# Banded attention layers: unpadded queries, and scores of two heads in row groups of 64

**Trace summary.** The page is one execution under the profiler, slowest core; times in us unless marked ns, Lnnn a source line. Parts: engine busy times, 40 slices in busy tenths (PEclk is TensorE's granted clock), DMA queues, the critical chain, the costliest instruction groups (busy, mean ns, idle before and its releaser), DMA issues. The chain is left out here.

```text
span 3375.8 us, 43633 instructions
## 1 busy us (share of the span) xinstructions
PE 2927.7 (87%) x15334; PEld 1346.2 (40%) x15334; DVE 2063.5 (61%) x3754; ACT 1739.2 (52%) x3498; POOL 367.0 (11%) x307
## 2 busy tenths in 40 slices
PE   6546999999997898988865699999999999969999
PEld 3211223322222373364322445545455454434444
DVE  4455999999953863964453376676666765733222
ACT  4304666666673563554432365575665755732222
POOL 0220000000002520520000201011010010004000
PEclk8757999999998998998887799999999999989999
DMA  0251020000001001100012211011010110034000
GB/s 21 74 58 20 1 26 4 1 1 1 1 1 46 26 2 42 34 2 7 10 61 62 51 26 38 1 39 30 10 38 9 30 38 1 1 101 75 0 0 13
DMA packets 70460, 84.68 MB, mean 25 GB/s; under 512 B 13242, under 2 KB 55652, under 8 KB 69732
## 3 DMA queue, kind: packets, MB, share of 16 engines
q1 hardware_dynamic: 64932, 74.56, 10.4%
q10 hardware_dynamic: 5312, 7.34, 0.7%
HBM read 52.23 MB, written 4.26 MB: 17 GB/s over the span
## 5 line engine op out<-in xcount | busy, mean ns | idle before, releaser
L897 ACT ACTIVATE probs_t<-psum 128x1024 f32<-128x1024 f32 x512 | 497.9, 1021 | 337.4 <-PE psum L878 337.2
L921 DVE TENSOR_REDUCE tops<-psum 128x1 f32<-128x512 f32 x960 | 606.8, 684 | 92.9 <-PE psum L851 89.3
L1845 ACT ACTIVATE probs<-psum,neg_max,unscale_l3a 128x512 f32<-128x512 f32 (+3 forms) x640 | 452.2, 713 | 114.1 <-DVE neg_max L1891 112.3
L1882 DVE TENSOR_REDUCE tops<-psum 128x1 f32<-128x512 f32 (+2 forms) x576 | 351.3, 619 | 164.7 <-PE psum L1736 161.7
L1763 PE MATMUL psum<-mats,probs 128*128 128x128 f32 x2176 | 335.1, 278 | 14.1 <-ACT probs L1845 4.9
L851 PE MATMUL psum<-ks_l1a,qs_l1a 96*128 96x512 bf16 x960 | 334.3, 388 | 3.7 <-DVE tops L921 3.7
L878 PE MATMUL psum<-qs_l1a,ks_l1a 99*128 99x512 bf16 x1024 | 305.0, 380 | 32.6 <-DMA qs_l1a<-max_pieces 31.8
L1763 PEld LDWEIGHTS psum<-mats,probs 128*128 128x128 f32 x2176 | 253.4, 141 | 178.0 <-issue 61.3
L1711 PE MATMUL psum<-probs_t,scratch 128*64 128x512 f32 (+3 forms) x1280 | 313.3, 555 | 4.9 <-ACT probs_t L1859 3.9
L867 PE MATMUL psum<-probs_t,scratch 128*32 128x512 f32 x2048 | 272.7, 605 | 0.6 <-ACT probs_t L897 0.6
L1732 PE MATMUL psum<-scratch,q_parts 128*128 128x512 f16 (+3 forms) x640 | 225.3, 352 | 52.2 <-ACT probs L1845 35.7
(11 more groups left out here) (348 smaller groups left out, 4475.4 us busy)
## 6 DMA issues: line engine op xcount, KB each, us to landing
xpos<-in_const_xpos SPq DMA_DIRECT2D x8, 1024.0 KB, 6.7
q_parts<-halves SPq DMA_DIRECT2D x128, 64.0 KB
scratch<-halves SPq DMA_DIRECT2D x128, 64.0 KB
k_low<-halves SPq DMA_DIRECT2D x128, 64.0 KB
xe_l3f<-combine_dram SPq DMA_DIRECT2D x4, 2048.0 KB, 14.6
qs_l1a<-pieces_dram SPq DMA_DIRECT2D x36, 128.0 KB
ks_l1a<-pieces_dram SPq DMA_DIRECT2D x36, 128.0 KB
w_l2f<-in_L_ffn_w ACTq DMA_DIRECT2D x2, 2048.0 KB, 11.2
```

The lines of the kernel that those rows point to most:

```text
L897: act.activation(probs_t[:, n % 4, :], k.psum[:, 2 * CH * (n % 2):2 * CH * (n % 2) + 2 * CH], ACT.Exp, scale=8.0 ** -0.5).then_inc(exped, 1)
L921: dve.tensor_reduce(tops[:, b % 2, m // NC, m % NC:m % NC + 1], ring_bank(e), AX.X, ALU.max)\
L1845: act.activation(probs[:, b % 2, n % 4, CH * j:CH * j + w], k.bank(c % S_BANKS, w), ACT.Exp, scale=unscale[:, h:h + 1], bias=neg_max[:, n ...
L1882: dve.tensor_reduce(tops[:, n % 2, j:j + 1], bank, AX.X, ALU.max).then_inc(part_max, 1)
```

**Timings so far.**

- time, median of 3 runs (lowest to highest): 3374.54 us (3373.56 to 3378.91)
- the profiled execution: own time, span: 3377.6 us, 3375.8 us
- mean granted clock of TensorE over the span: 0.935
- busy share of the span: PE, DVE, ACT, POOL: 87%, 61%, 52%, 11%
- the two layers with banded attention in the span: about 1056 to 1561 us
- VectorE's wait for the first scores of a layer (L1227): 5.05 us and 5.89 us
- busy PE, DVE, ACT in 1210 to 1240 us (steady attention tiles): 29.23, 19.53, 19.38 us; granted clock 1.00

**Reference program.**

```python
def rotary_xpos(q, k):
    ...
    q = q * cos * scale + rotate_half(q) * sin * scale
    k = k * cos / scale + rotate_half(k) * sin / scale
    return (q, k)

def local_attention(q, k, v):
    b, h, n, d = q.shape
    w = n // WINDOW
    bq = q.reshape(b, h, w, WINDOW, d) * QK_SCALE
    ...
    bk, bv = (look_around(bk), look_around(bv))
    ...
    sim = jnp.einsum('bhwid,bhwjd->bhwij', bq, bk)
    i = bt[:, :, None]
    j = btk[:, None, :]
    mask = (i < j) | (i > j + WINDOW) | (j == -1)
    sim = jnp.where(mask, -jnp.finfo(sim.dtype).max, sim)
    attn = jax.nn.softmax(sim, axis=-1)
    out = jnp.einsum('bhwij,bhwjd->bhwid', attn, bv)
    return out.reshape(b, h, n, d)

def _layer(x, wqkv, qs, ksc, wo, lg, lb, w1, b1, w2, b2):
    ...
    q = l2norm(q) * qs
    k = l2norm(k) * ksc
    q, k = rotary_xpos(q, k)
    o = local_attention(q, k, v)
    ...
```

**Modification.**

`window_qk` writes each query pair once, in one instruction over 128 partitions, into a tile `[128, 4, 2048]` without zeros, and the two clears of the padding are gone. `window_attention` forms the scores of a head from the 64 rows that hold it, with weights of 64 rows by 64 columns: head i of a pair in rows 64i to 64i+63, query half r in output partitions 64r to 64r+63. The heads stand in another order in the score banks (the even heads in the first bank, the odd ones in the second), every matmul that ends a quadrant's part increments the semaphore, and the mixing reads the transposed tile by the new places.

```diff
--- before.py
+++ after.py
@@ -992,7 +992,7 @@
                 act.activation(h[64:P, :], src_pad[64:P, 0:T], ACT.Copy).then_inc(high_copied, 1)
 
 
-def window_qk(k, w_qk, w_turned, columns, xpos_dram, q_pad, keys):
+def window_qk(k, w_qk, w_turned, columns, xpos_dram, queries, keys):
 
 
     nc = k.nc
@@ -1006,10 +1006,6 @@
 
         sq, log, inv = buffers[:, 0, 0:2, :], buffers[:, 0, 2:4, :], buffers[:, 1, 0:2, :]
         cos_part, sin_part, both = buffers[:, 1, 2:4, :], buffers[:, 2, 0:2, :], buffers[:, 2, 2:4, :]
-        rotations = [0]
-        for _, m in units:
-            rotations.append(rotations[-1] + (2 if m < 4 else 1))
-
         with nc.Block() as block:
             @block.sync
             def _(sp):
@@ -1062,24 +1058,20 @@
                         act.activation(log[:, u % 2, :], k.bank(6 + u % 2), ACT.Ln, bias=k.eps(1e-30)).then_inc(log_done, 1)
                         act.wait_ge(log_done, u + 1)
                         if u >= 2:
-                            act.wait_ge(rotated, rotations[u - 1])
+                            act.wait_ge(rotated, u - 1)
                         act.activation(inv[:, u % 2, :], log[:, u % 2, :], ACT.Exp, scale=-0.5).then_inc(inverted, 1)
 
             @block.gpsimd
             def _(pool):
 
 
-                pool.memset(q_pad[64:P, :, 0, :], 0.0).then_inc(cleared, 1)
+                pool.memset(keys[:, :, 0:64], 0.0).then_inc(cleared, 1)
                 pool.wait_ge(cleared, 1)
-                pool.memset(q_pad[0:64, :, 1, :], 0.0).then_inc(cleared, 1)
-                pool.wait_ge(cleared, 2)
-                pool.memset(keys[:, :, 0:64], 0.0).then_inc(cleared, 1)
-                pool.wait_ge(cleared, 3)
                 for n in range(len(units)):
                     pool.wait_ge(by_cos, n + 1)
                     pool.wait_ge(by_sin, n + 1)
                     if n >= 2:
-                        pool.wait_ge(rotated, rotations[n - 1])
+                        pool.wait_ge(rotated, n - 1)
                     pool.tensor_tensor(both[:, n % 2, :], cos_part[:, n % 2, :], sin_part[:, n % 2, :], ALU.add)\
                         .then_inc(added, 1)
 
@@ -1106,18 +1098,12 @@
                         c, m = units[u]
                         dve.wait_ge(added, u + 1)
                         dve.wait_ge(inverted, u + 1)
-                        if m < 4:
-                            places = [(slice(64 * s, 64 * s + 64), q_pad[64 * s:64 * s + 64, m, s, CH * c:CH * (c + 1)])
-                                      for s in range(2)]
-                        else:
-                            places = [(slice(0, P), keys[:, m - 4, 64 + CH * c:64 + CH * (c + 1)])]
-                        for rows, place in places:
-
-                            dve.scalar_tensor_tensor(out=place, in0=inv[rows, u % 2, :], scalar=1e12, in1=both[rows, u % 2, :],
-                                                     op0=ALU.min, op1=ALU.mult).then_inc(rotated, 1)
-
-
-def window_attention(k, q_pad, keys, wv, bands, ident, o):
+                        place = queries[:, m, CH * c:CH * (c + 1)] if m < 4 else keys[:, m - 4, 64 + CH * c:64 + CH * (c + 1)]
+                        dve.scalar_tensor_tensor(out=place, in0=inv[:, u % 2, :], scalar=1e12, in1=both[:, u % 2, :],
+                                                 op0=ALU.min, op1=ALU.mult).then_inc(rotated, 1)
+
+
+def window_attention(k, queries, keys, wv, bands, ident, o):
 
 
 
@@ -1168,15 +1154,20 @@
                         for half in range(2):
 
                             pe.matmul(k.bank(2 * (t % 2) + half), ident[:, :], bands[:, min(t, 1), :, :], start=True, stop=False)
-                            for i in range(4):
-                                h = 4 * half + i
-                                own = keys[:, h // 2, 64 + P * t:64 + P * (t + 1)]
-                                before = keys[:, h // 2, P * t:P * t + 64]
-                                q_first, q_second = (q_pad[:, h // 2, h % 2, P * t + 64 * r:P * t + 64 * r + 64] for r in range(2))
-                                pe.matmul(scores(t)[0:64, h, 0:64], q_first, own[:, 0:64], start=False, stop=False)
-                                pe.matmul(scores(t)[0:64, h, 64:P], q_first, before, start=False, stop=(i == 3))
-                                mm = pe.matmul(scores(t)[64:P, h, :], q_second, own, start=False, stop=(i == 3))
-                        mm.then_inc(scored, 1)
+                        for m in range(4):
+                            for r in range(2):
+                                for i in range(2):
+
+                                    rows, place = slice(64 * i, 64 * i + 64), 4 * i + m
+                                    q_half = queries[rows, m, P * t + 64 * r:P * t + 64 * r + 64]
+                                    own = keys[rows, m, 64 + P * t:64 + P * (t + 1)]
+                                    if r == 0:
+                                        pe.matmul(scores(t)[0:64, place, 0:64], q_half, own[:, 0:64], start=False, stop=False)
+                                        pe.matmul(scores(t)[0:64, place, 64:P], q_half, keys[rows, m, P * t:P * t + 64],
+                                                  start=False, stop=(m == 3)).then_inc(scored, 1)
+                                    else:
+                                        pe.matmul(scores(t)[64:P, place, :], q_half, own, start=False, stop=(m == 3))\
+                                            .then_inc(scored, 1)
                     if t >= 1:
                         u = t - 1
                         pe.wait_ge(scaled, u + 1)
@@ -1208,7 +1199,7 @@
                                     h = 2 * m + i
                                     mm = pe.matmul(k.bank(7)[64 * i:64 * i + 64, P * m + 64 * r:P * m + 64 * r + 64],
                                                    (v_odd[:, u % 2, :] if r else v_even[:, u % 3, :])[:, 64 * h:64 * h + 64],
-                                                   probs_t[:, u % 2, h, 64 * r:64 * r + 64],
+                                                   probs_t[:, u % 2, 4 * i + m, 64 * r:64 * r + 64],
                                                    start=True, stop=True)
                         mm.then_inc(mixed, 1)
 
@@ -1223,7 +1214,7 @@
                         share = inv[:, u % 2, :].unsqueeze(2).to_broadcast([P, 8, P])
                         dve.tensor_tensor(s[:, u % 2, :, :], s[:, u % 2, :, :], share, ALU.mult).then_inc(scaled, 1)
                     if t < NT:
-                        dve.wait_ge(scored, t + 1)
+                        dve.wait_ge(scored, 16 * (t + 1))
                         dve.tensor_reduce(neg_max[:, t % 2, :], scores(t), AX.X, ALU.max, negate=True).then_inc(max_done, 1)
                     if t >= 1:
                         u = t - 1
@@ -1371,10 +1362,10 @@
         for layer in range(2):
             columns = all_columns[:, layer, :]
             shifted_tokens(k, z, k.xnpad[:, LEAD:LEAD + T])
-            with nc.sbuf_tensor(f"q_{layer}", [P, 4, 2, T], F32) as q_pad, nc.sbuf_tensor(f"k_{layer}", [P, 4, 64 + T], F32) as keys:
-                window_qk(k, wqkv, w_turned, columns, A["const_xpos"], q_pad, keys)
+            with nc.sbuf_tensor(f"q_{layer}", [P, 4, T], F32) as queries, nc.sbuf_tensor(f"k_{layer}", [P, 4, 64 + T], F32) as keys:
+                window_qk(k, wqkv, w_turned, columns, A["const_xpos"], queries, keys)
                 o = k.scratch
-                window_attention(k, q_pad, keys, wqkv[:, 1024:1536], bands, ident, o)
+                window_attention(k, queries, keys, wqkv[:, 1024:1536], bands, ident, o)
 
             def low(dve, c):
                 return dve.tensor_copy(h[0:64, CH * c:CH * (c + 1)], z[0:64, 1 + CH * c:1 + CH * (c + 1)])
```

**After the run.** The edit saved 1.5% of the run time.

The kernel after takes 3325.87 us (median of 4 runs, 3313.46 to 3331.63) against 3374.05 us (4 runs, 3372.86 to 3378.91): a ratio of 0.985, 95% interval 0.982 to 0.988, 48 us less. The profiled execution took 3325.86 us, its span is 3324.1 us, its mean granted clock 0.94.

A forecast was written before the change was run, and what follows sets the result against it. VectorE was taken to bound the rotation stage, after GpSimd's clears, and a loop of ScalarE's exponentials and VectorE's scaling the attention tiles. Savings of 21 + 20 + 3 = 44 us gave 3330.5, placed at 3331 us; range 3315 to 3347.

The forecast's parts named there:

- VectorE sets the pace of the rotation stage with two writes of a query pair: First stage of each banded layer: one write per query pair makes TensorE the limit, saving 10.5 us a layer, 21 both.
- Without the clears VectorE's waits of 14.09 and 7.12 us go: Before VectorE's first rotation in each layer: waits for GpSimd's clears nearly vanish, leaving perhaps 0.5 us each, 20 us saved.
- Faster scores mostly lengthen TensorE's idle time: Attention stage: halved scores matter little; only each layer's first tile gains, 1 to 2 us, 3 us in all.
- If the four quadrants run one after another: Attention scores, rival: 5.2 us a tile, 1.8 over TensorE's slack, 58 us over 32 tiles, near 3391; slower given 0.03.
- a fall of the granted clock in the first stages: First stage: a falling granted clock would cost a little, so the forecast was placed at 3331 instead of 3330.5 us.

**Why the prediction was right, and which terms were off.**

**Main cause.** The kernel became 48 us faster (3374.05 to 3325.87 us) because the stage that rotates queries and keys is no longer held up by VectorE and GpSimd. With the new way of keeping queries alone, and the scores formed by the old matmuls, the two layers took 41.6 us less (431.3 to 389.6 us, from each layer's first projection to its last copy of results) and the kernel 3330.37 us. What it removed are two clears by GpSimd that VectorE's first rotation waited for, and a second VectorE write of each query pair that GpSimd's addition held up. The new scores alone gave 5.5 us in the trace, and 3373.82 us against 3372.2, which the times can't tell from nothing.

**VectorE sets the pace of the rotation stage with two writes of a query pair; with one, TensorE will, at 2.57 us a unit, and both layers save 21 us.** Right. A unit is one pair of heads in one chunk of 512 tokens, 32 a layer. The spans from first to last rotation fell from 88.86 and 88.87 us to 76.30 and 79.48, 22.0 us in all, and projections stand 2.57 us apart. Putting the second write back, with nothing else, cost 22.9 us (3350.55 us) and restored query units 3.71 us apart. The sum held a slip: by its own figures a span goes from 88.9 to 78 us, which is 10.9 us a layer and not 10.5, so 21.8 in all. For VectorE the prediction counted 2.05 us a unit, with 0.69 us for a query's write as for a key's. That holds where VectorE sets the pace: the keys' writes took 0.68 or 0.69 us in the kernel before. Once TensorE did, 28 of the 64 writes began behind an addition and took 1.39 to 1.80 us, each ending 0.55 us after that addition, and VectorE was busy for 55.95 of 60 us. It was still enough, as TensorE was busy for all 60. The prediction took the pair's 2.35 us from the trace without asking why two writes of 64 rows should cost over three times one of 128 rows (0.69 us). The cause is GpSimd: its addition of two tiles starts 0.2 us after the first write and the second write gets through only 0.5 us after the addition's end. When GpSimd wrote a constant to the same tile and read nothing, the two writes took 1.39 us and the kernel 3334.35 us, while it took 3350.55 us with the addition. A sum by instruction counts alone, with 0.69 us for the extra write, would have come to about 2.7 us for a query unit of the kernel before and 2.05 us for a key unit, a mean under TensorE's pace, and would have seen next to nothing to save in these spans. The Trainium skill, in "SBUF — State Buffer", section "Who interferes with whom", states this rule: a VectorE instruction with two inputs in SBUF contends with a GpSimd instruction that reads SBUF, not with one that only writes it. The traces agree, with 2.35 us against 1.39 us for the pair. The constant's write was also shorter than the addition (0.53 against 1.26 to 1.6 us); an addition as short was not tried.

**Without the clears VectorE's waits of 14.09 and 7.12 us go, 20 us in all.** Right in size: the time from first projection to first rotation fell by 11.97 and 6.95 us, 18.9 in all, as 1.68 and 0.17 us of waiting stay. With only the clears put back, the waits were 13.76 and 7.27 us, the layers took 21.3 us more, and the kernel 3342.81 us. The mechanism was incomplete for the first of the two layers, though: of its 14.09 us, about 7 were not the clears themselves. There a gap of 7.09 us stands between the last clear and GpSimd's first addition, and it is the price of the first addition in the kernel: with a tiny addition ahead of the clears the gap moved there (9.19 us, in the one run of that kernel), and none was left behind them. Behind the clears it lay bare on the path. Without them it runs from 1052.9 us, beside the transfer of the tables that VectorE waits for anyway, and only 1.68 us of it show.

**Faster scores mostly lengthen TensorE's idle time; only the first tile of each layer gains, 3 us in all.** Right in kind, too small in size. A steady tile takes 6.07 us before and after, the scores fell from 2.9 to 1.73 us, and TensorE's wait ahead of the transposes rose from 0.15 to 1.32 us. The loop that sets the tile is VectorE's scaling (1.22 us), TensorE's transposes (1.09), ScalarE's copy (0.60) and eight exponentials (2.8), and the reciprocal (0.20). The term was mis-sized: the attention stages gave 6.6 us. The waits for the first scores fell by 1.30 and 3.04 us, and 2.3 us more came behind them, 1.4 of them in the first layer between the first tile's maxima and the last's (91.92 to 90.51 us), 0.9 in the second behind the last maxima. What the term left out is the granted clock. At 0.50 throughout, the wait for the old scores is 5.89 us and for the new ones 3.92 us (with the new scores alone, in both layers): with the new scores alone the two waits fell by 3.1 us, which is the term as forecast. In the kernel after the same waits were 3.75 us at a mean clock of 0.67 and 2.85 us at 0.89. The 1.4 us stand where the kernel before had a clock of 0.50 from 1178.90 to 1182.31 us, over the first tile's transposes; the kernel after was at 1.00 there. What made the clock differ so at these places was not tried by itself.

**If the four quadrants run one after another the time ends near 3391 us.** It did not happen: matmuls in the four quadrants overlap (in one tile two of 64 columns and two of 128 begin between 1219.27 and 1219.30 us and take 0.27 to 0.32 us each), and mask and scores of a tile take 1.73 us. Its price was also low by its own rule. It took TensorE's slack as 0.5 us a tile, but TensorE waited 0.15 us ahead of the transposes and was busy for 29.23 of 30 us, so 2.3 us more a tile would have ended near 3400 us (an estimate from these figures). The Trainium skill says in "TensorE: Matmul & The Clock Gate", section "Part 3: Packing small matmuls — row/col tiling": small matmuls placed in different row and column tiles run at the same time in the array. The trace agrees, with 1.73 us against the 2.9 us of two column groups alone.

**The sum.** 3331 us was forecast, 44 us less by the terms; 47.5 us were found between the first projections and last copies: 18.9 for the starts, 22.0 for the rotations, 6.6 for the attention, against 20, 21 and 3. The forecast allowed for a fall of the granted clock in the first stages; it rose there, from 0.91 to 0.98 in the first layer and from 0.94 to 0.97 in the second (with the clears alone put back it was 0.92 and 0.96). In the steady attention tiles it is 1.00 in both kernels, although TensorE is idle more there after the change. The kernel's median moved by 48.2 us, and the two profiles lie 51.7 us apart, of which 4.1 us are the earlier start of the first layer. That the 3331 us lie so near the measured 3325.87 us is in part luck: that start alone moved by over 20 us between profiles, for a cause ahead of the change that these runs don't show.

**What to carry to other kernels.**

Where an instruction takes far longer than a larger one of the same kind (two times 64 rows in 2.35 us beside 128 rows in 0.69), look at what the neighbouring engine runs at that moment before pricing its removal: merging the two writes was worth 22.9 us because it also removed a collision with GpSimd. Without GpSimd's reading the two writes took 1.39 us and cost the layers nothing; whether the reading can be moved out of their way in a kernel that needs the addition was not tried. A padding has three prices, the clears, the extra writes and the rows of zeros in the matmuls, and here the first two, off TensorE, carried 41.6 of 47.5 us. Speeding up an engine that already waits in the steady tile gave little here, 5.5 us in the trace, 3.1 of them in the pipeline's fill, the waits for the first scores.

**What the runs showed of the hardware that was not expected.**

- A VectorE instruction with two inputs in SBUF and a GpSimd addition hold each other up: the write takes 0.68 us alone and 1.77 us when the addition began 0.05 us before it, and ends 0.56 us after the addition's end; the 28 writes that began 0.01 to 0.43 us after an addition's start all ended 0.55 to 0.56 us after its end. In the other order the addition takes 1.59 us or more, where it takes 1.26 when it begins first. The instructions that read PSUM and one tile of SBUF beside it (0.74 us each) took the same time beside additions.
- The first addition of two tiles on GpSimd comes late by 7 to 9 us: 7.09 us behind the clears in the kernel before, 6.93 us with the clears put back, 9.0 us from the trace's record of a pool configuration to the addition in the kernel after, part of which is a wait for its inputs, and 9.19 us in front of the tiny one. The second layer shows none of it. The Trainium skill, in "GPSIMD Engine Reference", section "Instruction dispatch", names about 6 us for the first call of a newly loaded operation, counted from such a configuration and without an instruction of its own in the profile. The gaps here are longer, 6.93 us and more; that they are the same thing is not shown.
- Scores of 64 rows by 64 columns in four quadrants took 1.73 us a tile with the mask, against 2.9 us over 128 rows and two column groups, a factor of 1.7 for twice as many quadrants. 16 semaphore increments a tile instead of one left the tile at 6.07 us, with the scores off the path.
